# One attention and feed-forward layer on eight cores: the last tile but one summed on its own, and the first half's hidden layer finished inside the loop

## The chip, the cores and the metric

The kernel runs on the eight cores of one Trainium2 chip. Each core computes 512 of the 4096 rows of the output (a batch of 4, each 1024 long, split in two) and reads the 1024 rows of its batch. No core waits for another. The time is device microseconds of the slowest core, as the median of several executions. The profile is of one more execution, on its slowest core. TensorE does the matmuls and transposes, ScalarE the exponentials, VectorE and GpSimd elementwise work, SyncE issues DMAs.

## The reference

With a batch of 4, 1024 rows, 128 channels, 16 heads of 8 channels:

```
n   = layernorm(x)                       # no gain or bias
q   = n * rotation ; k = n * entangle ; v = n      # by head and channel
x1  = x + softmax(q k^T / sqrt(8)) v
m   = layernorm(x1)
h   = bitlinear(m, w_fc) + gate * (m v^T fast_b^T u^T)       # 128 -> 512
out = x1 + bitlinear(relu(h)^2, w_proj)                      # 512 -> 128
```

`bitlinear` uses ternary weights: each weight divided by its row's mean magnitude, rounded and clipped to -1, 0 or 1, and multiplied by that mean.

## The kernel before

**Scores, exponentials, sums.** Scores are made transposed: 128 keys on the partitions, queries on the free axis. The exponentials of ScalarE (L454) go from PSUM to SBUF as `E`, and the sum over keys is a matmul with `V` as the stationary operand (`pv`, L616), whose ninth column of ones gives the denominator. The heads are in four groups of four. The first group runs ahead of the main loop. The other groups make the list `UNITS` of 48 units: groups 1 and 2 have 16 units each, all 512 queries wide, and the last group is done in two passes, first for the core's first 256 queries (n = 32 to 39, output 3) and then for the other 256 (n = 40 to 47, output 4). In these passes a unit is one tile of 128 keys for all four heads, so n = 40 + jt handles tile jt of the last output. One exponential reads one unit, two banks of PSUM (128x1024).

**The loop on TensorE.** It acts only at odd n. It waits for the exponential of unit n (`s_E`), issues scores (L596) up to three units ahead, does `other_work(n)`, and then the sums of the last two tiles. Engines run their own streams in program order, so whatever TensorE is told to wait for holds all behind it. `other_work` holds work from outside the loop at fixed places: transposed weights at n = 17 and 25, transposed outputs (L623) at n = 33 and 41, transposes of the first half's centred rows (`ffn_transpose(0)`, L640) at n = 43, and the first half of the hidden layer for the first 256 rows (`hidden_half(0)`, L644) at n = 45. All of these write one bank of PSUM, `aux_ps`, whose next turn begins when its reader is done (`take_aux`).

**Feed-forward in two halves.** The core's 512 rows are two halves of 256 (`QW`). For each: transposes of centred rows, a copy to `fT`, the hidden layer in `HC` = 4 pieces of 128 channels, relu, square, and the projection (`project`, L647) accumulated over the four pieces for each of the two tiles of 128 rows. A matmul in float32 shows as two records in the trace (the 16 projections are x32 on the page): a hidden half (two pieces) is x4, four projections are x8.

**The end before the change.** When the loop is over TensorE does the second hidden half of the first 256 rows into a bank of its own (`late_h`), waits for VectorE's copy of the last output (L971, `s_ev`) and transposes it (L623), does the projections of pieces 0 and 1 for both tiles of the first half, waits for VectorE's centred rows (L994, `s_fn`), transposes these (`ffn_transpose(1)`, L640), does the projections of pieces 2 and 3, waits for ScalarE's copy to `fT` (L464), and then does the hidden layer (four pieces) and the projections of the second half. ScalarE reads `late_h` (L460, L462), copies `fT`, takes the four relus of the second half (L467), and at the end scales the first half's two projected tiles (L472) for GpSimd's addition (L419) and the first store. VectorE squares the second half (L1061) and makes the last output rows (L1038) for the second store (SyncE, L355).

Of the kernel before, what the change touches and what calls it, by code (L numbers as in the profile page):

```python
# [19 lines left out]
P = 128  # L20
# [50 lines left out]
def width_of(G):  # L71
    return P * len(OUTPUTS[G][1])
# [54 lines left out]
W_AT = [17, 25]  # L127
FFN_T_AT = 43
FFN_H_AT = 45
WARM_UP = [15, 2, 2, 2]  # L130


def build(nc, x_in, rot, ent, fast_b, w_fc, w_proj, u_in, v_in, gate, out):
    with ExitStack() as ctx:
# [8 lines left out]
        def bank(i):  # L143
            return psum[:, HALF * i:HALF * (i + 1)]
# [12 lines left out]
        tail_att, tail_t = bank(HC), bank(HC + 1)[:, 0:QW]  # L157
        late_h, late_p = bank(2), [b[:, 0:P] for b in (aux_ps, o_bank)]
        tail_p = [bank(HC + t)[:, 0:P] for t in range(QT_TILES)]
# [125 lines left out]
        s_relu2 = sem("s_ffn_relu2")  # L285
        s_late_relu, s_late_relu2 = sem("s_late_relu"), sem("s_late_relu2")
        s_tail_relu = sem("s_tail_relu")
# [136 lines left out]
        def _(act):  # L424
# [32 lines left out]

            second = slice(HC // 2, HC)
            act.wait_ge(s_fc, 2)
            nc.scalar.activation(relu[:, 0, second, :].rearrange("p c n -> p (c n)"), late_h, ACT.Relu).then_inc(s_late_relu, 1)  # L460
            act.wait_ge(s_late_relu, 1)
            nc.scalar.activation(relu2[:, 0, second, :], relu[:, 0, second, :], ACT.Square).then_inc(s_late_relu2, 1)  # L462
            act.wait_ge(s_fT, 2)
            nc.scalar.copy(fT[:, 1, :], tail_t).then_inc(s_fTc, 1)  # L464
            for c in range(HC):
                act.wait_ge(s_fc, 2 + c + 1)
                nc.scalar.activation(relu[:, 1, c, :], tail_h[c], ACT.Relu).then_inc(s_tail_relu, 1)  # L467

            act.wait_ge(s_finv, 1)
            act.wait_ge(s_fp, 1)  # L470
            for t in range(QT_TILES):
                nc.scalar.activation(projected[:, t, :], late_p[t], ACT.Copy,  # L472
                                     scale=finv[:, t:t + 1]).then_inc(s_scaled, 1)


        @block.tensor
        def _(pe):
# [178 lines left out]
            def other_work(n):  # L656
                if n in OUT_AT:
                    r = OUT_AT.index(n)
                    pe.wait_ge(s_ev, r + 1)
                    take_aux((s_att, r + 1))  # L660
                    transpose_output(r, aux_ps)
                if n in W_AT:
                    transpose_weights(W_AT.index(n))
                if n == FFN_T_AT:
                    take_aux((s_fTc, 1))
                    ffn_transpose(0, ffn_ps)
                if n == FFN_H_AT:
                    take_aux((s_relu, 1))
                    hidden_half(0, aux_ps)

# [26 lines left out]
            ahead = BUFFERS  # L697
            for n, (G, jt, _) in enumerate(UNITS):
                if n % 2 == 1:
                    pe.wait_ge(s_E, FIRST_EXPS[TILES] + n + 1)  # L700
                    while ahead < len(UNITS) and ahead <= n + BUFFERS:
                        score(ahead)
                        ahead += 1
                    other_work(n)
                    if width_of(G) == QW:
                        pv(G, jt - 1)
                    pv(G, jt)

            hidden_half(1, late_h)
            pe.wait_ge(s_ev, len(RESULTS))  # L710
            transpose_output(len(RESULTS) - 1, tail_att)
            pe.wait_ge(s_relu2, 1)
            take_aux((s_scaled, QT_TILES))
            for c in range(HC // 2):
                for t in range(QT_TILES):
                    project(0, t, c, late_p[t])
            ffn_transpose(1, tail_t)
            pe.wait_ge(s_late_relu2, 1)
            for c in range(HC // 2, HC):
                for t in range(QT_TILES):  # L720
                    last = project(0, t, c, late_p[t])
            last.then_inc(s_fp, 1)
# [3 lines left out]
            for c in range(HC):  # L726
                pe.wait_ge(s_relu2, 1 + c + 1)
                for t in range(QT_TILES):
                    last = project(1, t, c, tail_p[t])
                    if c == HC - 1:  # L730
                        last.then_inc(s_fp, 1)
# [20 lines left out]
        def _(dve):  # L752
# [273 lines left out]

            def hidden_relu():
                half = slice(0, HC // 2)
                dve.wait_ge(s_fc, 1)
                nc.vector.tensor_scalar(relu[:, 0, half, :].rearrange("p c n -> p (c n)"), aux_ps, 0.0, None, ALU.max).then_inc(s_relu, 1)  # L1030
                dve.wait_ge(s_relu, 1)
                nc.vector.tensor_tensor(out=relu2[:, 0, half, :], in0=relu[:, 0, half, :], in1=relu[:, 0, half, :],
                                        op=ALU.mult).then_inc(s_relu2, 1)

            def last_output(t):
                dve.wait_ge(s_fp, 2 + t)
                rows = QT_TILES + t
# [15 lines left out]
            ffn_variance(0)  # L1053
            hidden_relu()
            evacuate(2)
# [39 lines left out]
```

## Time and profile before

| | |
|---|---|
| median of 3 runs | 90.44 us (90.25 to 90.49) |
| the profiled execution | 91.44 us |
| its span, on the slowest core | 89.7 us (the eight cores: 87.1 to 89.7) |
| PE matmuls busy | 79.2 us, 88% |
| PE weight loads busy | 28.8 us, 32% |
| ScalarE busy | 71.7 us, 80% |
| VectorE busy | 41.4 us, 46% |
| GpSimd busy | 23.3 us, 26% |

These shares are means over stages with different limits: a start with loads and norms, a long middle with the exponentials, and an end with the feed-forward of the second half. They tell which engines are worth a look. Which one sets the time of a stage is read from the chain and from the stretches below.

### The profile page before, as it was taken

What the parts mean: (1) busy time and instruction counts of PE and PEld (TensorE: products, weight loads), DVE (VectorE), ACT (ScalarE), POOL (GpSimd) and SP (SyncE); (2) the same over time, 40 slices, a digit from 0 to 9 for tenths busy, and PEclk for the clock granted to TensorE, in tenths of its full rate; (3) what the DMA queues carried; (4) which work ended last, traced back from release to release, by engine and by line L of the source; (5) the groups of instructions that cost most, each with busy time, mean ns of one, the idle gap of its engine ahead of it and who ended that gap; (6) DMA issues with size and microseconds to landing.
All of it is one profiled execution on the core that took longest, in us unless ns stands there. A gap on an engine that the chain in (4) does not pass through costs nothing.

```text
span 89.7 us, 1608 instructions; the slowest of 8 cores (87.1 to 89.7 us)
## 1 busy us (share of the span) xinstructions
PE 79.2 (88%) x635; PEld 28.8 (32%) x635; DVE 41.4 (46%) x120; ACT 71.7 (80%) x87; POOL 23.3 (26%) x40
## 2 busy tenths in 40 slices
PE   3988895999999997888878899899889999999970
PEld 1335344220222211111111221132254444568960
DVE  4288969999879607700000030030058025567460
ACT  4937824673898999999999999999999999807540
POOL 5829029910003999970000000000000000000030
PEclk9999998556999999999999999999999999999999
DMA  0765000002978998700000000000000000000003
GB/s 0 233 124 137 0 0 7 4 7 32 130 183 137 107 174 156 142 7 0 0 0 0 0 0 7 0 0 0 0 0 7 0 0 0 0 0 7 0 0 117
DMA packets 3898, 3.85 MB, mean 43 GB/s; under 512 B 1184, under 2 KB 2736, under 8 KB 3888
## 3 DMA queue, kind: packets, MB, share of 16 engines
q1 hardware_dynamic: 3744, 3.45, 20.3%
q10 hardware_dynamic: 144, 0.26, 0.8%
q8 instruction: 7, 0.11, 0.5%
q14 instruction: 3, 0.02, 0.1%
HBM read 1.09 MB, written 0.26 MB: 15 GB/s over the span
## 4 chain that ended last, share of the span: by engine, by line
ACT 51%; PE 36%; DMA 5%; DVE 4%; issue 1%; DVEq 0%; ACTq 0%
ACT E L454 48%; PE psum L616 11%; PE psum L526 11%; DMA X<-in_x 5%; PE psum L644 4%; PE psum L647 4%; ACT XN L435 2%; PE psum L596 2%; DVE bn L762 2%; PE psum L541 1%; PE psum L640 1%; ACT XT L439 1%; PE psum L623 1%; PE psum L532 1%; DVE Q L844 1%
## 5 line engine op out<-in xcount | busy, mean ns | idle before, releaser
L454 ACT ACTIVATE E<-psum 128x1024 f32<-128x1024 f32 (+2 forms) x64 | 57.7, 1069 | 3.8 <-PE psum L526 3.6
L616 PE MATMUL psum<-E,V 128*32 128x512 f32 (+1 forms) x320 | 35.1, 529 | 0.1
L596 PE MATMUL psum<-QT,KT 64*128 64x512 bf16 (+1 forms) x128 | 14.7, 327 | 4.2 <-ACT E L454 4.2
L419 POOL TENSOR_TENSOR y<-projected,X 128x256 f32<-128x256 f32 x1 | 0.7, 726 | 46.3 <-ACT projected L472 46.3
L616 PEld LDWEIGHTS psum<-E,V 128*32 128x32 f32 x320 | 7.5, 110 | 16.3 <-issue 9.2
L596 PEld LDWEIGHTS psum<-QT,KT 64*128 64x128 bf16 x128 | 4.3, 94 | 23.3 <-ACT E L454 22.2
L1025 DVE COPY W<-psum 128x512 f32<-128x512 f32 x2 | 1.4, 693 | 21.0 <-PE psum L633 21.0
L526 PE MATMUL psum<-Q_with_shift,K 32*128 32x512 f32 x56 | 9.9, 781 | 0.9 <-ACT E L454 0.9
L481 PE MATMUL psum<-warm 128*128 128x512 bf16 x21 | 6.7, 468 | 1.5 <-DVE warm L754 1.5
L971 DVE COPY o_sb<-psum 128x256 f32<-128x256 f32 (+1 forms) x3 | 1.5, 513 | 9.0 <-PE psum L616 9.0
L414 POOL TENSOR_TENSOR w_above<-w_above,w_below 128x512 f32<-128x512 f32 x2 | 2.9, 1467 | 10.0 <-DVE w_below L963 10.0
L526 PEld LDWEIGHTS psum<-Q_with_shift,K 32*128 32x128 f32 x56 | 2.6, 217 | 7.0 <-ACT E L454 5.9
L647 PE MATMUL psum<-W,relu 128*128 128x128 f32 x32 | 4.2, 278 | 0.0
L644 PE MATMUL psum<-fT,W 128*128 128x256 f32 x16 | 4.2, 392 | 0.0
L647 PEld LDWEIGHTS psum<-W,relu 128*128 128x128 f32 x32 | 3.9, 191 | 0.2
L481 PEld LDWEIGHTS psum<-warm 128*128 128x128 bf16 x21 | 2.4, 120 | 4.3 <-issue 2.1
L399 POOL COPY V<-XN 128x128 f32<-128x128 f32 (+1 forms) x6 | 2.6, 484 | 4.0 <-DVE shift_all L861 4.0
L454 ACT ACTIVATE E<-psum,shift_all 128x512 f32<-128x512 f32 (+1 forms) x2 | 2.1, 1110 | 1.8 <-PE psum L678 1.8
L1006 DVE TENSOR_TENSOR w_fc<-w_fc,low_rank 128x512 f32<-128x512 f32 x1 | 1.8, 1750 | 3.6 <-POOL w_fc L416 3.6
L385 POOL TENSOR_TENSOR rstd<-var,neg_half 128x2 f32<-128x2 f32 x4 | 2.7, 700 | 1.9 <-DVE var L774 1.9
L435 ACT ACTIVATE XN<-X,neg_mean_over_deviation,rstd 128x128 f32<-128x128 f32 x4 | 1.6, 482 | 1.8 <-DVE neg_mean_over_deviation L779 1.8
L644 PEld LDWEIGHTS psum<-fT,W 128*128 128x128 f32 x16 | 2.8, 190 | 0.9 <-issue 0.6
(126 smaller groups left out, 81.8 us busy)
## 6 DMA issues: line engine op xcount, KB each, us to landing
KT<-KS SPq DMA_DIRECT2D x6, 256.0 KB, 4.9
QT<-QS SPq DMA_DIRECT2D x6, 128.0 KB, 4.4
X<-in_x ACTq DMA_DIRECT2D x1, 256.0 KB, 4.3
X<-in_x SPq DMA_DIRECT2D x1, 256.0 KB, 4.1
w_fc<-in_L_ffn_w_fc SPq DMA_DIRECT2D x1, 256.0 KB, 3.9
w_proj<-in_L_ffn_w_proj SPq DMA_DIRECT2D x1, 256.0 KB, 4.6
out<-y SPq DMA_DIRECT2D x2, 128.0 KB, 1.8
u_sb<-in_L_ffn_u SPq DMA_DIRECT2D x1, 32.0 KB, 4.2
```

The source lines that it names most:

```text
L385: nc.gpsimd.tensor_tensor(out=rstd[:, tiles], in0=var[:, tiles], in1=neg_half[:, 0:STEP], op=ALU.pow).then_inc(s_rstd, 1)
L399: last = nc.gpsimd.tensor_copy(V[:, :, HG * g:HG * (g + 1), :][:, :, slots, at:at + D], channels)
L414: nc.gpsimd.tensor_tensor(out=o, in0=x, in1=z, op=op).then_inc(s_step, 1)
L435: nc.scalar.activation(XN[:, t, :], X[:, t, :], ACT.Identity, bias=nmr[:, t:t + 1], scale=rstd[:, t:t + 1]).then_inc(s_norm[0], 1)
L454: nc.scalar.activation(E[:, at:at + banks, :].rearrange("p k n -> p (k n)"), psum[:, HALF * first:HALF * (first + banks)], ACT.Exp, bias=s ...
L481: nc.tensor.matmul(ps, warm[:, 0:P], warm[:, :], start=True, stop=True)
L526: last = nc.tensor.matmul(bank(at), K0[rows, P * jt:P * (jt + 1)], queries[rows, :], start=True, stop=True, tile_position=(QUAD_ROWS * h, 0))
L596: last = nc.tensor.matmul(bank(unit_bank(n) + bk)[:, width * i:width * (i + 1)], KT[rows, x, P * jt:P * (jt + 1)], QT[rows, x, P * tiles[0 ...
L616: last = nc.tensor.matmul(o_bank[VW * h:VW * (h + 1), columns], V[:, jt, HG * g + h, :], E[:, at, width * i:width * (i + 1)], start=start, ...
L644: return nc.tensor.matmul(ps, W1[:, P * c:P * (c + 1)], fT[:, f, :], start=True, stop=True)
L647: return nc.tensor.matmul(ps, relu2[:, f, c, P * t:P * (t + 1)], W2[:, c, :], start=c == 0, stop=c == HC - 1)
L1006: wc.link(nc.vector.tensor_tensor(out=wfc[:, :, :], in0=wfc[:, :, :], in1=low_rank[:, :, :], op=ALU.add))
```

## The change

At n = 42 the transposes of the first half's centred rows are issued (before: n = 43). At n = 43 stands the first hidden half, and at n = 45 the second, both into `aux_ps`. The sums of tile 6 of the last output (n = 46) get a wait and a place of their own; tile 7 follows at n = 47. VectorE now takes relu and square of both hidden halves ahead of the last evacuation, and ScalarE's two operations on `late_h` go. Behind the loop the eight projections of the first half are spread: pieces 0 and 1 of tile 0 ahead of the wait for the last evacuation, pieces 2 and 3 of tile 0 and 0 and 1 of tile 1 behind the transposes of the output, pieces 2 and 3 of tile 1 behind the transposes of the centred rows. ScalarE scales the two projected tiles ahead of the second half's relus instead of behind them.

```diff
-FFN_T_AT = 43
-FFN_H_AT = 45
+FFN_T_AT = 42
+FFN_H_AT = [43, 45]
...
@@ ScalarE
-            second = slice(HC // 2, HC)
-            act.wait_ge(s_fc, 2)
-            nc.scalar.activation(relu[:, 0, second, :].rearrange("p c n -> p (c n)"), late_h, ACT.Relu).then_inc(s_late_relu, 1)
-            act.wait_ge(s_late_relu, 1)
-            nc.scalar.activation(relu2[:, 0, second, :], relu[:, 0, second, :], ACT.Square).then_inc(s_late_relu2, 1)
             act.wait_ge(s_fT, 2)
             nc.scalar.copy(fT[:, 1, :], tail_t).then_inc(s_fTc, 1)
+            act.wait_ge(s_finv, 1)
+            for t in range(QT_TILES):
+                act.wait_ge(s_fp, t + 1)
+                nc.scalar.activation(projected[:, t, :], late_p[t], ACT.Copy, scale=finv[:, t:t + 1]).then_inc(s_scaled, 1)
             for c in range(HC):
                 act.wait_ge(s_fc, 2 + c + 1)
                 nc.scalar.activation(relu[:, 1, c, :], tail_h[c], ACT.Relu).then_inc(s_tail_relu, 1)
-
-            act.wait_ge(s_finv, 1)
-            act.wait_ge(s_fp, 1)
-            for t in range(QT_TILES):
-                nc.scalar.activation(projected[:, t, :], late_p[t], ACT.Copy,
-                                     scale=finv[:, t:t + 1]).then_inc(s_scaled, 1)
...
@@ TensorE, other_work
-                if n == FFN_H_AT:
-                    take_aux((s_relu, 1))
-                    hidden_half(0, aux_ps)
+                if n in FFN_H_AT:
+                    i = FFN_H_AT.index(n)
+                    take_aux((s_relu, i + 1))
+                    hidden_half(i, aux_ps)
...
@@ TensorE, the loop and the end
             for n, (G, jt, _) in enumerate(UNITS):
+                if n % 2 == 0 and n == FFN_T_AT:
+                    pe.wait_ge(s_E, FIRST_EXPS[TILES] + n + 1)
+                    other_work(n)
+                if n == len(UNITS) - 2:
+                    pe.wait_ge(s_E, FIRST_EXPS[TILES] + n + 1)
+                    pv(G, jt)
                 if n % 2 == 1:
...
                     other_work(n)
-                    if width_of(G) == QW:
+                    if width_of(G) == QW and n < len(UNITS) - 1:
                         pv(G, jt - 1)
                     pv(G, jt)
 
-            hidden_half(1, late_h)
+
+            pe.wait_ge(s_relu2, 2)
+            for c in range(HC // 2):
+                project(0, 0, c, late_p[0])
             pe.wait_ge(s_ev, len(RESULTS))
             transpose_output(len(RESULTS) - 1, tail_att)
-            pe.wait_ge(s_relu2, 1)
-            take_aux((s_scaled, QT_TILES))
+            for c in range(HC // 2, HC):
+                last = project(0, 0, c, late_p[0])
+            last.then_inc(s_fp, 1)
             for c in range(HC // 2):
-                for t in range(QT_TILES):
-                    project(0, t, c, late_p[t])
+                project(0, 1, c, late_p[1])
             ffn_transpose(1, tail_t)
-            pe.wait_ge(s_late_relu2, 1)
             for c in range(HC // 2, HC):
-                for t in range(QT_TILES):
-                    last = project(0, t, c, late_p[t])
+                last = project(0, 1, c, late_p[1])
             last.then_inc(s_fp, 1)
...
@@ VectorE
-            hidden_relu()
+            hidden_relu(0)
+            hidden_relu(1)
             evacuate(2)
             add_attention(2, tail_att)
             ffn_variance(1)
```

`hidden_relu(i)` is the old function with the half as an argument, its two operations 128x512 each.

## Rows read from the trace of the kernel before

**Rows 1.** The cores: span in us and mean granted TensorE clock.
```profile
core 7: 89.7 us, clock 0.962
```

**Rows 2.** Stretches: length, then busy us (instructions) of PE, PEld, DVE, ACT, POOL; clock.
```profile
72.77:79.91 7.14, 7.14 (x93) 3.65 (x93) 3.85 (x14) 5.44 (x6) 0.00 (x0) 1.00 0.00 0
79.91:86.99 7.08, 7.08 (x48) 6.30 (x48) 4.00 (x16) 3.65 (x9) 0.73 (x1) 1.00 0.01 2
```

**Rows 3.** The chain that ended last, in order of time: start, length, what.
```profile
72.77 0.61 PE psum L596 x8
...
74.74 0.54 PE psum L596 x8
75.29 0.37 PE psum L640 x2
75.66 1.00 PE psum L616 x16
76.66 0.33 PE psum L596 x4
76.98 1.06 PE psum L644 x4
78.04 1.86 PE psum L616 x32
79.91 1.06 PE psum L644 x4
80.97 0.22 PE psum L623 x2
81.19 0.89 PE psum L647 x8
82.08 0.37 PE psum L640 x2
82.45 1.03 PE psum L647 x8
83.47 1.73 PE psum L644 x8
85.20 1.57 PE psum L647 x14
```

**Rows 4.** Timeline, ScalarE: start, length, engine, line, operation, count.
```profile
69.84 8.36 ACT L454 ACTIVATE E<-psum 128x1024 f32<-128x1024 f32 x9
```

**Rows 5.** Timeline, VectorE and TensorE's weight loads in the loop's end.
```profile
72.61 0.42 DVE L971 COPY o_sb<-psum 128x256 f32<-128x256 f32 x1 [3.28 <-PE psum L616]
...
73.30 0.20 PEld L623 LDWEIGHTS psum<-ident,o_sb 128*128 128x128 f32 x2 [0.21 <-DVE o_sb L971]
...
74.28 0.23 DVE L994 TENSOR_TENSOR centred<-centred,att 128x64 f32<-128x64 f32 x1
...
78.08 0.69 DVE L1030 TENSOR_SCALAR relu<-psum 128x512 f32<-128x512 f32 x1 [0.88 <-PE psum L644]
78.81 0.69 DVE L1032 TENSOR_TENSOR relu<-relu 128x512 f32<-128x512 f32 x1
```

**Rows 6.** Timeline behind the loop, VectorE, ScalarE and the stores.
```profile
79.97 0.42 DVE L971 COPY o_sb<-psum 128x256 f32<-128x256 f32 x1 [0.48 <-PE psum L616]
...
81.73 0.23 DVE L994 TENSOR_TENSOR centred<-centred,att 128x64 f32<-128x64 f32 x1
...
82.48 0.37 ACT L464 COPY fT<-psum 128x256 f32<-128x256 f32 x1 [0.22 <-PE psum L640]
...
83.94 1.68 ACT L467 ACTIVATE relu<-psum 128x256 f32<-128x256 f32 x4 [1.09 <-PE psum L644]
84.36 1.72 DVE L1061 TENSOR_TENSOR relu<-relu,psum 128x256 f32<-128x256 f32 x4 [1.19 <-ACT relu L467]
...
85.52 0.62 ACT L472 ACTIVATE projected<-psum,fvar_inverse 128x128 f32<-128x128 f32 x2
...
86.97 0.89 SPq L355 DMA_DIRECT2D out<-y  x2
```

More of the change, by code:

```diff
@@ L157, in build @@
         tail_att, tail_t = bank(HC), bank(HC + 1)[:, 0:QW]
-        late_h, late_p = bank(2), [b[:, 0:P] for b in (aux_ps, o_bank)]
+        late_p = [b[:, 0:P] for b in (aux_ps, o_bank)]
         tail_p = [bank(HC + t)[:, 0:P] for t in range(QT_TILES)]
@@ L285, in build @@
         s_relu2 = sem("s_ffn_relu2")
-        s_late_relu, s_late_relu2 = sem("s_late_relu"), sem("s_late_relu2")
         s_tail_relu = sem("s_tail_relu")
@@ L726, in _ @@
             for c in range(HC):
-                pe.wait_ge(s_relu2, 1 + c + 1)
+                pe.wait_ge(s_relu2, 2 + c + 1)
                 for t in range(QT_TILES):
@@ L1025, in copy_weights, with hidden_relu @@
                 nc.vector.tensor_copy(W1[:, :] if i == 0 else W2[:, :, :].rearrange("p c n -> p (c n)"), aux_ps).then_inc(s_wd, 1)
-            def hidden_relu():
-                half = slice(0, HC // 2)
-                dve.wait_ge(s_fc, 1)
+            def hidden_relu(i):
+                half = slice(HC // 2 * i, HC // 2 * (i + 1))
+                dve.wait_ge(s_fc, i + 1)
                 nc.vector.tensor_scalar(relu[:, 0, half, :].rearrange("p c n -> p (c n)"), aux_ps, 0.0, None, ALU.max).then_inc(s_relu, 1)
-                dve.wait_ge(s_relu, 1)
+                dve.wait_ge(s_relu, i + 1)
                 nc.vector.tensor_tensor(out=relu2[:, 0, half, :], in0=relu[:, 0, half, :], in1=relu[:, 0, half, :],
@@ L1035, in last_output @@
             def last_output(t):
-                dve.wait_ge(s_fp, 2 + t)
+                dve.wait_ge(s_fp, QT_TILES + t + 1)
                 rows = QT_TILES + t
```

## The prediction, made before the changed kernel had run

> **What bounds the kernel now.** I read the cores first, then the chain that ended last, then the busy time by stretch, and last the order of the engines in time. The profiled execution took 91.44 us; its slowest core spans 89.7 us [rows 1], so 1.74 us lie around the span. The median of the runs is 90.44 us, 1.00 us below the profiled execution. The sum below is a difference made in the profiled span; I add it to the median.
>
> The chain says where ScalarE hands over to TensorE. Its pieces from 72.77 us on are all TensorE until 86.77 us, back to back [rows 3]. The exponentials come one each 0.93 us (nine in 8.36 us, each record overlapping the next a little) and the last, of unit 47, ends at 78.20 us [rows 4]. Counted back from there, unit 41 ended near 72.6 us, and that is the last exponential for which TensorE stood still. The sums of tiles 6 and 7 of the last output, which need unit 47, are the second half of the 1.86 us piece that starts at 78.04 us [rows 3], so they start near 78.97 us, 0.77 us after their operand was there. TensorE is behind, not waiting. The stretches say the same: TensorE is busy 7.14 of 7.14 us between 72.77 and 79.91 us, and 7.08 of 7.08 us from there to 86.99 us [rows 2]. The reader should see in this that both places where the program has a dependency in the tail are already filled with matmuls: the evacuation of the last output (79.97 to 80.39 us [rows 6]) lies under a hidden half, and VectorE's division and addition under four projections.
>
> So the change moves matmuls within a stretch in which TensorE never stops. Their number does not change. Whatever it moves into the loop is paid there in full, and it gets back at most the same amount in the tail, less the idle time that it opens.
>
> **The change part by part.** I call P the end of the last sums (79.91 us before) and T the start of the second half's transposes of centred rows (82.08 us before) [rows 3].
>
> Transposes of the first half, from after the scores at n=43 to ahead of them at n=42. They need the centred addition, which ends at 74.51 us [rows 5], and exponential 42, which ends near 73.6 us [rows 4]. TensorE is busy with the sums of n=41 until 74.74 us [rows 3], so neither wait costs anything, with 0.23 us to spare. Behind the wait stand the scores of units 45 and 46. They start 0.37 us later (the price of two transposes, 75.29 to 75.66 us), at 75.11 instead of 74.74 us. Exponential 45 would have started near 75.3 us; it gets its scores near 75.5 us, so ScalarE loses about 0.2 us. ScalarE isn't on the path here, as the 0.77 us above show. Cost 0.
>
> The first hidden half at n=43. Its operand is a copy of 128x256 by VectorE, 0.42 us by the same shape in [rows 6]: transposes done 75.11 us, copy done about 75.57 us. The scores (0.54 us [rows 3]) keep TensorE until 75.65 us, so again no idle time, but only 0.08 us of cover; a slower signal costs 0.1 us at most. The half takes 1.06 us [rows 3], to 76.71 us, and the sums of tiles 2 and 3 (1.00 us) end at 77.71 us, where before they ended at 76.66 us.
>
> Score of unit 47, queued behind that: 77.71 to 78.04 us instead of 76.66 to 76.98 us. Exponential 47 now starts near 78.15 us instead of near 77.1 us, and ends near 79.25 us. ScalarE stands for about 0.7 us. Its reader, the sum of tile 7, comes at 80.47 us (below). Cost 0; if TensorE's backlog were gone, this is what would come to the surface.
>
> The second hidden half at n=45, with its wait for VectorE's first reading. VectorE reads the first half about 76.8 to 77.5 us (0.69 us [rows 5]); the half starts at 78.04 us. No wait. It ends at 79.10 us. The sums of tiles 4 and 5 follow to 80.04 us and those of 6 and 7, each with its own wait, to 80.97 us. Splitting the pair wins nothing, since exponential 46 is long done when TensorE gets there. P goes from 79.91 to 80.97 us: **+1.06 us**. The insertion is one piece of 1.06 us; eight such records in one run take 1.73 us [rows 3], 0.87 us for four, so the lower end of what a half costs in this place is 0.87 us. The upper end, with another seam between different kinds of matmul, I take as 1.06 plus 0.15 us, which is what seams seem to cost here (1.06 less 0.87, rounded). I take 1.06, the row of the same instructions in the same place.
>
> VectorE's reading of the second half (both operations: 78.08 to 79.50 us for the first half, 1.42 us [rows 5]) now stands ahead of the evacuation on its engine. It starts at 79.15 and ends at 80.57 us, 0.4 us ahead of P. Cost 0. It replaces ScalarE's relu and square, which stood off the path.
>
> After the sums. Before: a hidden half (1.06), transposes (0.22), four projections (0.89), together P to T in 2.17 us. After: two projections (0.5), which fill the evacuation until P+0.50. The copy ends at P+0.48 us. From its end to TensorE's weight load the trace shows 0.27 us at the previous evacuation (73.03 to 73.30 us [rows 5]); at the other end, the centred addition ends at 81.96 us [rows 6] and the chain has the transposes at 82.08 us, and there TensorE was busy too, so it could be 0.05 us. The transposes then start at P+0.53 to P+0.75, and take 0.22 us in a run but 0.37 us at the seam of 75.29 us. After them four projections, 0.89 to 1.03 us. VectorE's part (81.19 to 81.96 us, 0.77 us) is shorter than these. T = P + 1.75 to P + 2.15; I take P+1.93 (0.6, 0.4, 0.93): **-0.24 us**, ends -0.02 and -0.42.
>
> After the second half's transposes. Before: transposes 0.37, four projections 1.03, hidden layer at T+1.39. After: transposes 0.37 and two projections 0.51, to T+0.88. ScalarE's copy ends at 82.85 us [rows 6], T+0.77, so it is covered if its signal takes up to 0.11 us. Hidden layer at T+0.88 to T+0.99: **-0.47 us**, ends -0.40 and -0.51.
>
> ScalarE now makes the two scaled copies ahead of the relus. They take 0.62 us [rows 6] from T+0.80 to T+1.42. The first relu would be due 0.47 us after the hidden layer begins (83.47 to 83.94 us), at T+1.37: 0.07 us late. The cover is TensorE: it does the four hidden pieces in 1.73 us and projects afterwards without a stop, while VectorE's last product is ready at 86.08 us [rows 6], and the first of its projections falls near 86.5 us (85.20 plus 12 of 16 records of 0.11 us). The late 0.07 us stays under these 0.4. Cost 0, at worst 0.1.
>
> The outputs. GpSimd's addition and the first store leave the end. The two stores were issued in 0.89 us from 86.97 us [rows 6], the first issue over when the second's rows were made, so no queue goes away: 0, with 0.1 us as the most a store alone could gain.
>
> **Sum:** 1.06 - 0.24 - 0.47 = +0.35 us. The profiled execution would go from 91.44 to 91.79 us, and the median from 90.44 to **90.8 us**. The terms at their kind ends (0.87 - 0.42 - 0.51, and 0.1 of the store) give -0.16, at their hard ends (1.21 - 0.02 - 0.40, plus 0.1 and 0.1 for the thin covers) +0.99.
>
> A check by conservation: the same matmuls in a stretch without idle time can't become shorter, apart from seams. What grows is the idle time around the two evacuations (about 0.1 to 0.25 us at the first, 0 to 0.1 us at the second) and a transposition no longer hidden in a run (0.15 us). That gives +0.1 to +0.5 us, around the sum.
>
> One rule reads the loop otherwise. In [rows 2] the weight loads are busy 3.65 of 7.14 us (51%) in the loop's end, and 6.30 of 7.08 us (89%) in the tail. The Trainium skill, Perfetto Trace Analysis, Identifying the Most-Contended Engine, says that busy matmuls are a bad measure of TensorE's headroom, and that the weight loads' share is a better one. By that rule the loop has room for the hidden half and the tail has not; the first rival is what it would give.
>
> **The rivals.**
>
> A, the faster side: the hidden half sinks into slack of the loop's end. Place: between the scores and the sums of n=43 and n=45. For it: weight loads at 51% [rows 2], and TensorE's ends are modelled. Against it: VectorE began the evacuation at 79.97 us, 0.06 us after the modelled end, and that is an event of another engine; and 0.87 us of the 1.06 are the pace of the same instructions in an unbroken run. Price: wholly absorbed -0.71 us (89.7 us); half absorbed -0.18 us (90.3 us). It makes the kernel measurably faster once the half costs under 0.44 us. Even then VectorE's 1.42 us of reading ahead of the evacuation would put a floor under P.
>
> B, no change: the loop costs what I say, but both waits behind it open at their early ends (-0.42 and -0.51 us): +0.13 us, 90.6 us. For it: VectorE starts within 0.06 us of TensorE's end [rows 3, 6]. Against it: 0.27 us at the only other evacuation shown [rows 5].
>
> C, more than the sum: TensorE waits at the thin places (copy of the first half at n=43, the evacuation at 0.27 us, the scaled copies), each once: 0.1, 0.22 (T at P+2.15 instead of P+1.93) and 0.1 us on top of +0.35, so +0.77 us, 91.2 us. For it: 0.08 us of cover at the first. Against it: all three together is much.
>
> D, the half-finished move: the change's waits do not open where it says (the single sum of tile 6 ahead of exponential 47). I expect that part to do nothing in any case; it is in the sum at 0.
>
> **How the numbers follow.** The measurement can tell 0.3%, 0.27 us, from no change. Forecast (+0.27 to +0.6) 0.47, C 0.14, B (within 0.27 either way) 0.29, A 0.10. So slower 0.61, same 0.29, faster 0.10. The range from 90.3 to 91.2 us leaves out the deep part of A and the hard part of C.
>
> **What would show it.** Right: the last sums end about 1.06 us later against the exponential 41; a gap of ScalarE of some 0.7 us ahead of the last exponential; from the last sums to the second transposes about 1.9 us and from there to the hidden layer about 0.9 us; the tail from there unchanged, 3.5 us to the last projection. Wrong: the last sums less than 0.5 us later (A), or TensorE idle at n=42 or n=43 behind VectorE (C), or the relus of the second half setting the last projections.

## The result

The changed kernel took 91.76 us (median of 4 executions, 91.34 to 92.11). The kernel before, measured with it, took 90.47 us. The ratio is 1.013, with a 95% interval of 1.0076 to 1.0184. The direction is the one forecast; the size, +1.3 us against +0.35 us, is not, and 91.76 us lies above the range. Some executions run in a slower state: below, ratios and the counts and spans of cores are of the other executions, medians and ranges of all.

The profiled execution went from 91.44 to 92.11 us, +0.67 us, half of what the medians say. Its chain of waits, on the slowest core (core 5), in order of time: start, length, what. TensorE's lines are L588 scores, L615 transposes of an output, L608 sums, L632 transposes of centred rows, L636 hidden layer, L639 projections.

```profile
72.86 0.61 PE psum L588 x8
...
74.83 0.37 PE psum L632 x2
75.20 0.54 PE psum L588 x8
75.75 0.07 issue
75.81 1.10 PE psum L636 x4
76.91 1.00 PE psum L608 x16
...
78.24 1.06 PE psum L636 x4
79.30 1.86 PE psum L608 x32
81.16 0.64 PE psum L639 x4
81.81 0.34 PE psum L615 x2
82.15 0.89 PE psum L639 x8
83.04 0.36 PE psum L632 x2
83.41 0.45 PE psum L639 x4
...
83.87 1.99 PE psum L636 x8
85.87 1.57 PE psum L639 x14
```

Both chains begin with the scores issued at n=41, the last ones for which TensorE waited. Measured from there, piece by piece against [rows 3]:

| from the scores at n=41 | before | after | difference |
|---|---|---|---|
| to the end of the last sums (P) | 7.14 us (72.77 to 79.91) | 8.30 us (72.86 to 81.16) | +1.16 |
| P to the second half's transposes (T) | 2.17 us | 1.88 us | -0.29 |
| T to the end of the second half's hidden layer | 3.12 us (82.08 to 85.20) | 2.83 us (83.04 to 85.87) | -0.29 |
| from there | 1.57 us of projections | 1.57 us | 0 |

The sum is +0.58 us. It is the same on all eight cores within 0.02 us: from these scores to VectorE's first output row it is 14.11 to 14.12 us on each core before, and 14.68 to 14.69 us on each core after. So the tail explains 0.57 us, and some 0.7 us of the medians' difference isn't in it.

The -0.29 us behind T have two parts, and one of them was on no list. In the kernel before, the projections of pieces 2 and 3 waited there for ScalarE's square of the second hidden half:

```profile
81.63 0.63 ACT L462 ACTIVATE relu<-relu 128x512 f32<-128x512 f32 x1
...
82.31 0.97 PEld L647 LDWEIGHTS psum<-W,relu 128*128 128x128 f32 x8
```

The square ends at 82.26 us and the weight load follows 0.05 us later, 0.30 to 0.31 us behind that of the transposes on every core. In the changed kernel, where VectorE squares early, it is 0.17 us on every core. So 0.13 us of the gain are this wait. The row of matmuls showed none of it, as it runs on without a gap.

The timeline shows what stands at the seams. Columns: start, length, engine, line, operation; in brackets the idle time ahead and what ended it.

```profile
75.78 0.73 PEld L636 LDWEIGHTS psum<-fT,W 128*128 128x128 f32 x4 [0.32 <-DVE fT L1052]
...
78.28 1.02 ACT L453 ACTIVATE E<-psum 128x1024 f32<-128x1024 f32 x1 [0.77 <-PE psum L588]
...
83.45 0.37 ACT L458 COPY fT<-psum 128x256 f32<-128x256 f32 x1 [4.14 <-PE psum L632]
...
83.72 0.64 ACT L462 ACTIVATE projected<-psum,fvar_inverse 128x128 f32<-128x128 f32 x2
...
83.87 1.59 PEld L636 LDWEIGHTS psum<-fT,W 128*128 128x128 f32 x8 [0.21 <-ACT fT L458]
...
84.61 1.68 ACT L465 ACTIVATE relu<-psum 128x256 f32<-128x256 f32 x4 [0.26 <-PE psum L636]
```

The first row is the wait for VectorE's copy in the loop. The second is the gap ahead of the last exponential, 0.77 us (forecast 0.7), and harmless as forecast. The fifth is the hidden layer starting 0.05 us after ScalarE's copy ends (83.82 us): here TensorE waits for the copy. The last shows that the scaled copies hold nothing up: the first relu starts 0.25 us after them, when TensorE has its operand.

### The profile page after: what moved, and what is told of

The parts are those of the page before. It is cut to its first block, busy times and chain, and to the rows that moved or that the text cites. A ratio compares the mean times of both kernels' runs of the same rounds, so it can differ in the third digit from the quotient of the medians.

```text
span 90.4 us, 1608 instructions; the slowest of 8 cores (87.3 to 90.4 us)
## 1 busy us (share of the span) xinstructions
PE 80.0 (88%) x635; PEld 28.7 (32%) x635; DVE 42.8 (47%) x122; ACT 70.8 (78%) x85; POOL 23.3 (26%) x40
## 3 DMA queue, kind: packets, MB, share of 16 engines
HBM read 1.09 MB, written 0.26 MB: 15 GB/s over the span
## 4 chain that ended last, share of the span: by engine, by line
ACT 50%; PE 36%; DMA 5%; DVE 4%; issue 2%; DVEq 0%; ACTq 0%
ACT E L453 48%; PE psum L608 11%; PE psum L518 11%; DMA X<-in_x 5%; PE psum L636 5%; PE psum L639 4%; ACT XN L434 2%; PE psum L588 2%; DVE bn L762 2%; PE psum L533 1%; PE psum L632 1%; PE psum L615 1%; ACT XT L438 1%; PE psum L524 1%; DVE Q L844 1%
## 5 line engine op out<-in xcount | busy, mean ns | idle before, releaser
L608 PE MATMUL psum<-E,V 128*32 128x512 f32 (+1 forms) x320 | 35.0, 529 | 0.1
L588 PE MATMUL psum<-QT,KT 64*128 64x512 bf16 (+1 forms) x128 | 14.7, 327 | 4.2 <-ACT E L453 4.2
L608 PEld LDWEIGHTS psum<-E,V 128*32 128x32 f32 x320 | 7.4, 110 | 16.4 <-issue 9.4
L588 PEld LDWEIGHTS psum<-QT,KT 64*128 64x128 bf16 x128 | 4.3, 94 | 23.1 <-ACT E L453 21.8
L639 PE MATMUL psum<-W,relu 128*128 128x128 f32 x32 | 4.3, 278 | 0.0
L636 PE MATMUL psum<-fT,W 128*128 128x256 f32 x16 | 4.2, 397 | 0.1
L639 PEld LDWEIGHTS psum<-W,relu 128*128 128x128 f32 x32 | 4.0, 191 | 0.5 <-DVE relu L1032 0.4
```

What stands on the lines that cost most here:

```text
L588: last = nc.tensor.matmul(bank(unit_bank(n) + bk)[:, width * i:width * (i + 1)], KT[rows, x, P * jt:P * (jt + 1)], QT[rows, x, P * tiles[0 ...
L608: last = nc.tensor.matmul(o_bank[VW * h:VW * (h + 1), columns], V[:, jt, HG * g + h, :], E[:, at, width * i:width * (i + 1)], start=start, ...
L636: return nc.tensor.matmul(ps, W1[:, P * c:P * (c + 1)], fT[:, f, :], start=True, stop=True)
L639: return nc.tensor.matmul(ps, relu2[:, f, c, P * t:P * (t + 1)], W2[:, c, :], start=c == 0, stop=c == HC - 1)
```

## The experiments

Where times run "from the scores", it is from the scores at n=41 to VectorE's evacuation of the last output and then on. I read them on every core; they agree within 0.02 us. The kernel before has 7.21 us to the evacuation, 2.03 us to the weight load of the second transposes, 1.20 us to that of the hidden layer, and 3.68 us to the first output row, 14.12 us in all. The changed kernel has 8.37, 1.74, 0.90 and 3.68 us, 14.69 us in all.

**The change once more, with more executions.** No edit.

> The changed kernel once more, beside the kernel before. In the traces at hand the chain from unit 41's scores to the last output rows is 0.58 us longer than before (14.69 against 14.11 us), but the medians lie 1.3 us apart. Theory 1 (the change costs only what its chain shows; the rest is which core drew a stretch of half clock on TensorE between 15 and 22 us, which sets the slowest core and is not tied to the change): with more executions of both, the difference comes down to +0.4 to +0.8 us (ratio 1.004 to 1.009), and cores of equal mean clock are 0.6 us apart. Theory 2 (the change costs 1.3 us, in part outside the tail): the difference stays at +1.2 us or more, and cores of equal clock are 1.2 us apart.

Measured: 91.36 us (12 executions) against 90.88 us of the kernel before (35 executions, 90.04 to 91.83), ratio 1.0051 (1.0009 to 1.0092). Theory 1: +0.48 us, in its range. The kernel before alone covers 1.8 us. The cores, sorted by mean granted clock:

| mean clock of the core | share of cores before / after | median span before | median span after |
|---|---|---|---|
| 1.00 | 46% / 38% | 87.7 us | 88.1 us |
| 0.98 | 50% / 59% | 88.4 us | 89.1 us |
| 0.96 | 4% / 4% | 89.5 us | 90.0 us |

At equal clock the cores are 0.4 to 0.7 us apart, and one kernel's cores are 1.8 us apart between the clocks. The time is the slowest of eight, so it depends much on whether a core at 0.96 is among them. In this kernel's own view of the cores the longest span stands beside the lowest clock; its three cores at 1.000 span 87.8 to 88.3 us:

```profile
core 3: 90.2 us, clock 0.960
```

The first comparison had 4 executions of each; two of the changed kernel's four had a core at 0.96, in the slowest place. Against the medians here, its kernel before was 0.41 us low and its changed kernel 0.40 us high, which with 0.48 us makes the 1.29 us. Its interval doesn't hold the 1.0051 found here, though the two intervals overlap.

**The sums of tiles 6 and 7 as a pair again.**

```diff
-                if n == len(UNITS) - 2:
-                    pe.wait_ge(s_E, FIRST_EXPS[TILES] + n + 1)
-                    pv(G, jt)
...
-                    if width_of(G) == QW and n < len(UNITS) - 1:
+                    if width_of(G) == QW:
```

> The changed kernel with the sums of tiles 6 and 7 as a pair at n=47 again. Theory (TensorE is behind at this place, exponential 46 long done): chain from unit 41's scores to the last sums as in the changed kernel, 8.30 us within 0.05, whole chain 14.69 within 0.05 us; no change of time. Rival (the split is what costs, by an extra wait in the row of sums): the sums get 0.1 us or more shorter.

Measured: 8.37 to 8.38, 1.74, 0.90, 3.68 us, 14.69 us, the changed kernel to a hundredth; 91.43 us. Summing the last tile but one on its own does nothing, neither gain nor cost.

**The loop's part alone.** The projections stand as before.

```diff
-            pe.wait_ge(s_relu2, 2)
-            for c in range(HC // 2):
-                project(0, 0, c, late_p[0])
             pe.wait_ge(s_ev, len(RESULTS))
             transpose_output(len(RESULTS) - 1, tail_att)
+            pe.wait_ge(s_relu2, 2)
-            for c in range(HC // 2, HC):
-                last = project(0, 0, c, late_p[0])
-            last.then_inc(s_fp, 1)
             for c in range(HC // 2):
-                project(0, 1, c, late_p[1])
+                for t in range(QT_TILES):
+                    project(0, t, c, late_p[t])
             ffn_transpose(1, tail_t)
             for c in range(HC // 2, HC):
-                last = project(0, 1, c, late_p[1])
-            last.then_inc(s_fp, 1)
+                for t in range(QT_TILES):
+                    last = project(0, t, c, late_p[t])
+                    if c == HC - 1:
+                        last.then_inc(s_fp, 1)
```

> The changed loop (hidden halves at n=43 and 45, VectorE reads both), with the projections placed as before: four behind the output's transposes, four behind the centred rows' transposes, none ahead of the evacuation's wait. Theory (TensorE pays the hidden half in the loop; the tail gives back through the shorter wait and through fewer projections ahead of the hidden layer): last sums +1.16 us as in the changed kernel; from there to the centred rows' transposes 1.75 us (0.55 wait, 0.35, 0.89), less than the 1.88 of the changed kernel, since no seam with projections is ahead; from these transposes to the end of the hidden layer 3.12 us as before, because its weights load while the four projections run, against 2.83 in the changed kernel. Whole chain 14.85 us, +0.74 against before. Rival (spreading the projections gives what the sum said, 0.24 and 0.47 us): whole chain 0.71 us or more longer than the changed kernel's less seam, 15.2 us or more.

Measured: 8.37, 1.74, 1.07, 3.68 us, 14.86 us; 91.58 us, ratio 1.0089 (1.0048 to 1.013). The whole chain is the expected one, but its parts are not: 1.84 us from the last sums to the transposes (expected 1.75) and 2.99 us from there to the end of the hidden layer (82.75 to 85.74 us, expected 3.12). From its last sums on:

```profile
79.00 1.91 PE psum L608 x32
...
80.94 0.43 DVE o_sb L969
...
...
83.11 0.89 PE psum L639 x8
84.01 1.73 PE psum L636 x8
```

With no filler ahead of the evacuation, its copy (0.43 us) is on the path. Still the transposes come as early as in the changed kernel, 1.74 us after the copy's start in both. Two projections ahead of the evacuation therefore gained nothing there; they only left two fewer to do behind the second transposes. Of the 1.20 us that the kernel before has there, 0.13 us are gone in this version already: the wait for ScalarE's square. What the spreading brings is 0.17 us in all (14.86 less 14.69), ahead of the hidden layer. It would be more, but with four projections ahead of it the layer's eight records take 1.73 us, with two, and behind the wait for ScalarE's copy, 1.99 us.

**Both hidden halves in a row at n=45.** Transposes at n=43 as before; the second half into bank 5.

```diff
-FFN_T_AT = 42
-FFN_H_AT = [43, 45]
+FFN_T_AT = 43
+FFN_H_AT = 45
...
+                    hidden_half(0, aux_ps)
+                    hidden_half(1, late_h)
```

> The changed kernel with transposes at n=43 as before and both hidden halves one behind the other at n=45 (the second into a bank of its own), so no wait for VectorE's copy in the loop and no late score of unit 47. Theory (the insertion costs its own matmuls and little else): last sums 0.87 to 1.06 us later than before, against 1.16 in the changed kernel; ScalarE's exponentials run without a gap; chain 14.4 to 14.6 us. Rival (the 0.8 us gap of ScalarE ahead of the last exponential is on the path): last sums 0.5 us or less later than before.

Measured: 8.07, 1.79, 0.90, 3.68 us, 14.44 us; 91.28 us, ratio 1.0063 (1.0019 to 1.0106). Its chain is the shortest of the complete versions of the change. TensorE's sums end 8.00 us after the scores (80.29 against 72.29 us), 0.86 us later than before, so the half costs its own pace (0.87 us by [rows 3]) and no more. The rival falls: ScalarE has no gap here, and TensorE is still 0.86 us late. The timeline shows a second limit at nearly the same time:

```profile
77.60 0.69 DVE L1030 TENSOR_SCALAR relu<-psum 128x512 f32<-128x512 f32 x1 [0.88 <-PE psum L636]
78.33 0.69 DVE L1032 TENSOR_TENSOR relu<-relu 128x512 f32<-128x512 f32 x1
...
78.36 1.93 PE L608 MATMUL psum<-E,V 128*32 128x256 f32 x32
78.94 0.69 DVE L1030 TENSOR_SCALAR relu<-psum 128x512 f32<-128x512 f32 x1
79.66 0.69 DVE L1032 TENSOR_TENSOR relu<-relu 128x512 f32<-128x512 f32 x1
80.36 0.42 DVE L971 COPY o_sb<-psum 128x256 f32<-128x256 f32 x1
```

VectorE's four operations run one behind the other from 77.60 us on, and the evacuation starts 0.01 us after the last of them. It is also 0.07 us behind the sums, as in the other kernels (79.91 to 79.97 us, 81.16 to 81.23 us), so VectorE costs nothing at this place yet. It would cost as soon as TensorE came earlier. The projections wait for the same square and start at 80.41 us, 0.12 us behind the sums, which is why the second number is 1.79 and not 1.74 us.

**The second half left out.** One bf16 matmul of 16 columns stands in its place, so half of the first half's hidden layer isn't computed.

```diff
+                if i == 1:
+                    nc.tensor.matmul(ps[:, 0:16], warm[:, 0:P], warm[:, 0:16], start=True, stop=True).then_inc(s_fc, 1)
+                    return
```

> The changed kernel with the second hidden half of the first 256 rows left out of the loop: one matmul of 16 columns in bf16 stands in its place, so half of the first half's hidden layer isn't computed. Theory (in the loop's end TensorE pays for every matmul): from unit 41's scores to the evacuation 7.3 to 7.45 us, so about 1.0 us less than the 8.37 us of the changed kernel; behind it the tail is the same (1.74, 0.90, 3.68 us). Rival (part of the hidden half lies in slack behind the exponentials): 0.5 us less or not even that.

Measured: 7.43, 1.74, 0.90, 3.68 us. TensorE's piece is 0.12 us where it was 1.06 us, and the evacuation is 0.94 us earlier, exactly the difference. There is no slack for this half in the loop's end, though the weight loads' share of 51% [rows 2] seemed to leave room. This is one execution; its eight cores agree within 0.02 us.

**The halves apart.** As the version with both at n=45, but the second goes between the sums of tiles 5 and 6, and those of 6 and 7 are a pair.

> As the version with both halves at n=45 (evacuation at 8.07 us, 0.86 us later than in the kernel before), but the second half goes between the sums of tiles 5 and 6; nothing waits for VectorE's copy. Theory (a hidden half costs 0.87 us in a row and some 0.2 us more when it stands apart, between other kinds of matmul; the wait for the copy cost 0.1 us): evacuation at 8.27 us, which with 0.1 us of waiting makes the changed kernel's 8.37. Rival (the extra 0.3 us of the changed kernel against both halves at n=45 is its late exponential or the wait alone): 8.07 to 8.1 us here.

Measured, in one execution: 8.71, 1.89, 0.90, 3.68 us, 15.17 us. I was wrong on the evacuation and right on TensorE's part of it. The chain:

```profile
78.91 1.07 PE psum L636 x4
...
80.01 0.70 DVE relu L1028
...
80.74 0.70 DVE relu L1030
...
81.49 0.71 PE psum L639 x4
```

Apart, the second half costs 1.07 us instead of 0.86 in a row. But it ends at 79.98 us (78.91 plus 1.07), one pair of sums (1.00 us) ahead of the last sums' end, and VectorE needs 1.42 us to read it, so the evacuation and the projections wait for VectorE. That is 0.44 us on top of 8.27 us. The 1.07 us against 0.86 us are 0.2 us for standing apart, and with the 0.1 us of waiting at n=43 they are the 0.30 us between 8.37 and 8.07 us. The wait for VectorE is the floor that the prediction named for rival A: in the changed kernel VectorE is done 0.4 us ahead of the sums (80.75 against 81.16 us), here it is late.

**A filler for the clock, in both kernels.** The start needed a look of its own, since a core's clock there goes with its place among the eight. Core 7 of the kernel before, a row of its timeline (L526 are the first group's scores) and stretches of 2 us: bounds, length, busy us (instructions) of PE, PEld, DVE, ACT, POOL, granted clock:

```profile
15.41 2.09 PE L526 MATMUL psum<-Q_with_shift,K 32*128 32x512 f32 x8 [0.93 <-ACT E L454]
```
```profile
14.00:16.00 2.00, 1.07 (x8) 0.77 (x11) 1.97 (x4) 1.42 (x2) 2.00 (x5) 0.73 0.06 12
16.00:18.00 2.00, 2.00 (x12) 0.37 (x8) 1.97 (x2) 1.14 (x2) 2.00 (x2) 0.50 0.00 0
18.00:20.00 2.00, 2.00 (x12) 0.52 (x8) 1.97 (x4) 1.56 (x3) 0.34 (x1) 0.50 0.04 8
20.00:22.00 2.00, 2.00 (x12) 0.20 (x8) 1.93 (x5) 0.38 (x1) 0.00 (x0) 0.56 0.06 11
```

From the stretch in which TensorE stands for 0.93 us (it waits for the first exponentials) the clock falls to 0.50, that is 1.2 instead of 2.4 GHz, and the scores take 2.09 us instead of 1.14 us. On other cores of the same run it stays at 1.00.

```diff
             nc.tensor.matmul(aux_ps[:, 0:P], warm[:, 0:P], warm[:, 0:P], start=True, stop=True).then_inc(s_S, 1)
+            warm_up(4, aux_ps)
```

> The kernel before with four matmuls of 128x512 in bf16 (0.2 us each, result unused) in the 0.93 us in which TensorE waits for the first exponentials, near 14 us. Theory (that idle time, after the thin stretch from 10 to 12 us, is where TensorE's clock falls to half on some cores until about 22 us; such cores are 0.7 us later for a mean clock of 0.98 and 1.8 us for 0.96, and the slowest core of eight nearly always is one of them): fewer cores at 0.98 and 0.96, median 0.5 to 1.2 us lower. Rival (the filler is too little or too late): the same shares of cores at each clock, median within 0.2 us, or up to 0.2 us worse as the filler holds up the next scores.

> The changed kernel with the same filler. Theory: as for the kernel before, and the difference between the two stays at +0.4 to +0.6 us, since the tail doesn't depend on the start. Rival: the filler does nothing and both stand where they stood.

Measured: with the filler 95 of 96 cores of the kernel before, and all 88 of the changed kernel, have a mean clock of 1.00 (0.99 or more); without it 41% of the cores have, in the same comparison. The medians are 90.43 us and 90.97 us, so the change costs +0.54 us once no clock is in it, close to the chain's +0.57. The kernel before with filler spreads over 1.0 us (90.08 to 91.04). It gains less than hoped, 0.9983 (0.9952 to 1.0014) against the kernel without: cores at full clock got later, 88.1 us against 87.5 us. In the timeline of core 4 (L481 are the fillers, L616 sums) TensorE stops inside a group of scores:

```profile
13.95 0.81 PE L481 MATMUL psum<-warm 128*128 128x512 bf16 x3
14.83 1.13 PE L526 MATMUL psum<-Q_with_shift,K 32*128 32x512 f32 x7
16.66 0.58 PE L526 MATMUL psum<-Q_with_shift,K 32*128 32x512 f32 x1 [0.70 <-issue]
```

It stops for 0.70 us (0.50 to 1.09 us over the eight cores) ahead of the eighth score, where the program has no wait. The kernel before has such a stop as well, at full clock, on its core 4, behind the third of the sums:

```profile
16.28 1.69 PE L616 MATMUL psum<-E,V 128*32 128x512 f32 x8 [0.20 <-ACT E L454]
```
```profile
16.28 0.14 PEld L616 LDWEIGHTS psum<-E,V 128*32 128x32 f32 x3 [1.03 <-ACT E L454]
16.92 0.15 PEld L616 LDWEIGHTS psum<-E,V 128*32 128x32 f32 x5 [0.50 <-issue]
```

So the filler did not make the stop. In both kernels eleven matmuls stand between L678 and the stop: eight scores and three sums without the filler, four fillers and seven scores with it. Inside the scores it costs more. From L678 to the next scores behind the sums, core 4 needs 4.12 us without the filler (13.78 to 17.90 us) and 4.51 us with it (13.67 to 18.18 us).

**Where that stop comes from.** Three kernels place TensorE's program differently against boundaries of 256 instructions (`FETCH_BLOCK`): the filler with offsets 248 and 192, and the kernel before, without a filler, with offset 192. A fourth has a filler of fewer instructions. The first edit:

```diff
-            pe.addr_align(FETCH_BLOCK, offset=0, max_nops=0)
+            pe.addr_align(FETCH_BLOCK, offset=248, max_nops=0)
```

> The kernel before with the four fillers, its TensorE program placed 8 instructions earlier against the boundaries of its fetched blocks (offset 248 instead of 0 in the alignment ahead of the transposes of rows). With the filler alone TensorE stood 0.70 to 0.77 us for no cause that the profile names, inside the second group of scores, and cores at full clock were 0.5 us later than in the kernel before. Theory (this is the program's next block arriving late, and the fillers pushed the boundary forward into the scores): the stop moves behind the scores again, and the median falls by 0.3 to 0.5 us against the filler alone, to 0.8 to 1.0 us below the kernel before. Rival (the stop is of the fillers' own making): it stays where it is.

> The same with the program placed 64 instructions earlier (offset 192). Theory (late block): the stop leaves the stretch from 14 to 19 us altogether, as the next block has more time to arrive; median 1.0 to 1.5 us below the kernel before, unless the boundary that now lies near 10 us stops TensorE there. Rival: as above.

> The kernel before without filler, placed 64 instructions earlier. Theory (clock and placement are separate causes): the sum over the first tile, 1.69 us long in the kernel before on a core at full clock, takes 1.06 us; cores at full clock gain up to 0.6 us, but half the cores still fall to half clock, so the median gains 0.6 us at most. Rival (the placement has no effect): within 0.2 us of the kernel before.

Measured: 93.47, 94.32 and 94.60 us, ratios 1.025 (1.0189 to 1.031), 1.0366 (1.0311 to 1.0421) and 1.0379 (1.0316 to 1.0441), all three much slower, and my forecast of the time was wrong in each. A second stop appeared. In the waits of TensorE, on the slowest core, it stands ahead of L678, the first matmul behind the branch over the general path, in this order of kernels:

```profile
PE psum L678 <- issue: 2.6, 1, 2.6
```
```profile
PE psum L678 <- issue: 3.1, 1, 3.1
```
```profile
PE psum L678 <- issue: 3.3, 1, 3.3
```

With offset 192 all eight cores have it, 1.0 to 3.3 us long. With offset 248 only three have it: cores 0 and 3 stop for 2.58 and 3.02 us and span 91.0 us, core 4 stops for 0.97 us, and the other five span 87.4 to 88.4 us. On these five the first stop did what I expected. On core 2 it stands in the sums again:

```profile
16.68 0.14 PEld L616 LDWEIGHTS psum<-E,V 128*32 128x32 f32 x3 [1.03 <-ACT E L454]
17.27 0.15 PEld L616 LDWEIGHTS psum<-E,V 128*32 128x32 f32 x5 [0.45 <-issue]
```

Fifteen matmuls now stand between L678 and the stop (four fillers, eight scores, three sums) instead of eleven. Four matmuls with their weight loads are the eight instructions of the shift. So the first stop sits at a place that moves with the program's placement, and the rival, that the fillers make it, falls. Full-clock cores have a median of 87.6 us here, against 88.1 us with the filler alone.

The large stops cost more than their length, for the clock falls too: in the last kernel 33 of 40 cores have a mean of 0.96. That placement matters, and that the added stop stands at the branch's target, is shown. That a block of the program had not arrived is argued: no row names a fetch. The Trainium skill, Runtime: NRT & Kernel Launch, Instruction fetch mechanics, says that instructions come in blocks of 256 and that a taken branch to a block that isn't at hand has to wait for it. The place of the large stops agrees, with 2.6 to 3.3 us on the slowest cores. The same section has the crossing of a block's end as mostly hidden. If the first stop is such a crossing, its 0.70 us are against that. Why only some cores stop at the branch with offset 248 stays open.

The filler of fewer instructions, against the version with four:

```diff
-            warm_up(4, aux_ps)
+            nc.tensor.matmul(aux_ps, ident[:, :], X[:, 0:OT, :].rearrange("p t c -> p (t c)"), start=True, stop=True)
```

> The kernel before with one float32 matmul of 128x512 as filler instead of four in bf16: as long (0.85 us), but fewer instructions. Theory: all cores at full clock as with four fillers, and the stop moves by half as far, so it still falls into the scores or just behind; median 0.4 to 0.9 us below the kernel before. Rival (four separate matmuls are needed to hold the clock): part of the cores fall to half clock again.

Measured: 89.93 us (7 executions, 89.78 to 90.61) against 91.05 us of the kernel before beside it, ratio 0.9879 (0.9833 to 0.9925). This kernel beats both, by more than the 0.9 us I gave at most. All 56 cores stand at 1.00 (0.99 or more). Core 2 in one of the same stretches, and its start:

```profile
14.00:16.00 2.00, 1.98 (x10) 0.35 (x9) 1.97 (x3) 1.98 (x2) 2.00 (x4) 1.00 0.06 12
```
```profile
13.76 1.08 PE L679 MATMUL psum<-X,ident 128*128 128x512 f32 x2
14.85 1.14 PE L526 MATMUL psum<-Q_with_shift,K 32*128 32x512 f32 x8
16.19 0.62 PE L616 MATMUL psum<-E,V 128*32 128x512 f32 x1 [0.20 <-ACT E L454]
17.04 1.06 PE L616 MATMUL psum<-E,V 128*32 128x512 f32 x7 [0.23 <-issue]
```

TensorE is busy 1.98 of 2.00 us where it was 1.07, and the scores follow without a stop. The stop is again behind the eleventh matmul record from L678 (two of the filler, eight scores, one sum). It isn't shorter for that. The 0.23 us are only what the modelled end of the first sum leaves of it: the eight sums take 1.91 us here (16.19 to 18.10 us; 1.4 to 2.1 us over the eight cores), against 1.7 to 1.8 us on the four full-clock cores of the kernel before and 1.06 us without a stop. From L678 to the next scores it is 4.34 us (13.69 to 18.03 us), between the other two kernels. So this filler gains by the clock, and loses less than the four do by where the stop falls (full-clock cores have a median of 87.8 us, with the four 88.1 us).

## Why the prediction missed

**What held.** TensorE pays for the hidden half in the loop, in full: rival A gets nothing (the version without it ends 0.94 us earlier, the 1.06 us of the half less the 0.12 us of its stand-in). The loop's 51% of weight loads did not mean room, so the reading that led to rival A fails. The split of tiles 6 and 7 is worth nothing. ScalarE's gap ahead of the last exponential (0.77 us, forecast 0.7) and its scaled copies don't show in the time. P to T gave 0.29 us, forecast 0.24, in its bounds, though not through the two projections ahead of the evacuation. The stores gave nothing. The sign follows from these.

**Step 1, the insertion: +1.16 us, not +1.06.** The missing 0.10 us, a term that the sum put at nothing, is the wait for VectorE's copy at n=43, the place with 0.08 us of cover. The copy ended at 75.66 us and the weight load came 0.12 us later, with 0.07 us of issue and a slower first piece (1.10 us) behind it. I had written "0.1 us at most" and put 0 in the sum. The 1.06 us itself was the right row: 1.07 measured when apart, 0.86 when the halves stand in a row.

**Step 2, T to the end of the hidden layer: -0.29 us, not -0.47.** I measured the gain from one matmul piece's start to another's, 83.47 us before. But before the change the weights of that layer were already loading then:

```profile
83.20 1.38 PEld L644 LDWEIGHTS psum<-fT,W 128*128 128x128 f32 x7
```

From the first weight load to the end of the layer it is 2.0 us in both kernels (83.20 to 85.20, 83.87 to 85.87). Under the projections 0.27 us of that is hidden; behind the wait for ScalarE's copy nothing is, and the piece in the chain grows from 1.73 to 1.99 us. So the layer's first matmul did come earlier, by 0.56 us (T+1.39 to T+0.83), but it took 0.26 us longer from there. The right price starts from the weight load: T+1.12 before, T+0.83 after. The Trainium skill, TensorE: Matmul & The Clock Gate, Step-by-step, says that TensorE takes weight loads ahead of matmuls in flight, so that the next weights load under the running matmul; the 0.27 us agree. The rows add that with a wait in front there was no such overlap (83.87 us for both). Priced from the weight load the term is -0.29 us.

The prediction also said that ScalarE's relu and square "stood off the path". They did not: the square held the projections by 0.13 us in the kernel before. That was inside the 1.03 us that I took for four projections (0.89 us where nothing waits), so half of it went into the forecast of the changed kernel as if it were TensorE's pace (0.51 us for two, measured 0.45).

The two steps and the 0.05 us of P to T turn +0.35 into +0.58 (0.35 + 0.10 + 0.18 - 0.05). That is just above the upper end of my conservation check, +0.5, which had no term for weight loads that stand behind a wait.

**Step 3, the addition to the median, is what put the time outside the range.** With +0.58 us on 90.44 us it would have been 91.02 us, inside. I took 90.44 us, the median of three, as fixed, and built the range from the terms alone. The same kernel has 90.88 us over 35 executions and spans 1.8 us, and in the rows that I read the sign of it stood: eight cores from 87.1 to 89.7 us with the longest at a clock of 0.962 [rows 1]. 90.88 + 0.57 us would be 91.45; the measured 91.36 us of twelve executions agrees. The first four, at 91.76 us, had 3 of 32 cores at 0.96 (9% against 4%), and their kernel before came out 0.41 us low. That the change itself costs no more than its chain is shown by the pair of kernels with filler (+0.54 us), and the equal-clock cores (0.4 to 0.7 us) agree. That the rest of the first 1.29 us was the draw of cores fits this, but the clocks of that kernel before's four executions are not on record. Why a core draws the half clock and its neighbour doesn't stays open.

## What to carry to other kernels

Where the engine that sets the end never stops, moving its work can only open idle time: count the two seams and each wait, and price a start behind a wait from the weight load, not from the matmul. A reader that is put ahead of another on its engine sets a floor (VectorE's 1.42 us) that appears as soon as the path shortens. If the time is the slowest of eight cores, sort the spans by clock before comparing medians, and look at what makes a core late: here one filler matmul (1.08 us by its records) in the first 15 us was worth 1.1 us, twice what the whole change of the tail cost. And a row of matmuls without a gap can still hide a wait: look at when the weight loads start.

## What the runs showed that I had not expected

An idle stretch of 0.93 us goes with a half clock on half of the cores or more (51 to 59% in three comparisons), for about 7 us on core 7, and one float32 matmul in it keeps all 56 cores at full clock. The time of a version can move by 4% with the placement of unchanged instructions (94.60 against 91.05 us, ratio 1.0379), by a stop of 1.0 to 3.3 us at the target of one branch and the half clock that comes with it. A smaller stop stands a fixed number of instructions behind L678: eleven matmuls with no filler and with either filler, fifteen when the program is placed eight instructions earlier. A filler moves the work that the stop falls into, and with it what the stop costs.
